# Random features: new orders on all engines, and the small constant of the denominators added by ScalarE

**Profile.** How to read it: one execution, slowest core, us unless ns; L and a number is a source line. 1 busy time by engine, 2 the same in 40 slices (tenths; PEclk the granted TensorE clock), 3 DMA queues, 4 the chain that set the end, 5 groups by cost and what they waited for, 6 DMA issues and landing times. The chain is left out here.

```text
span 1740.6 us, 54083 instructions
## 1 busy us (share of the span) xinstructions
PE 1627.7 (94%) x17861; PEld 1109.8 (64%) x17861; DVE 1487.1 (85%) x3284; ACT 1299.6 (75%) x3588; POOL 1155.0 (66%) x1143
## 2 busy tenths in 40 slices
PE   5888888869999999999999997999999999998997
PEld 3555555536777777767765654777777777775664
DVE  4888888888999999999967767899999999996996
ACT  5888888848889898898972225989989989985221
POOL 2566666667777777777762325777777777775664
PEclk9999999999999999999999999999999999999999
DMA  3211111111111111111123321111111111113442
GB/s 122 66 49 48 48 48 48 44 48 42 35 43 44 33 42 45 33 42 45 34 59 94 97 60 41 43 38 42 39 39 42 38 40 42 36 41 86 113 123 85
DMA packets 201097, 94.04 MB, mean 54 GB/s; under 512 B 82578, under 2 KB 192060, under 8 KB 201020
## 3 DMA queue, kind: packets, MB, share of 16 engines
q1 hardware_dynamic: 201020, 93.06, 20.2%
HBM read 51.00 MB, written 25.23 MB: 44 GB/s over the span
## 5 line engine op out<-in xcount | busy, mean ns | idle before, releaser
L877 ACT ACTIVATE pr<-banks,nb,rr 128x128 f32<-128x128 f32 x1024 | 456.2, 464 | 5.8 <-DVE nb L946 5.7
L778 POOL TENSOR_TENSOR rr<-ss,half_neg 128x16 f32<-128x16 f32 x128 | 374.3, 2924 | 19.1 <-POOL ss L775 17.1
L795 POOL TENSOR_TENSOR pr<-pr,rl 128x512 f32<-128x512 f32 x256 | 266.2, 1040 | 101.8 <-DVE rl L908 101.8
L916 DVE TENSOR_REDUCE ss<-sq 128x16 f32<-128x1024 f32 x128 | 156.1, 1220 | 80.6 <-ACT sq L826 66.9
L1247 ACT ACTIVATE f_g<-banks,b_s 128x512 f32<-128x512 f32 (+1 forms) x96 | 65.9, 686 | 200.9 <-PE banks L1331 192.7
L877 ACT ACTIVATION_READ_ACCUMULATOR pr<-banks,nb,rr 128x1 f32 x1024 | 215.6, 211 | 0.0
L924 DVE TENSOR_REDUCE mx<-banks 128x8 f32<-128x1024 f32 x128 | 156.0, 1219 | 9.2 <-PE banks L1053 8.5
L786 POOL TENSOR_TENSOR krot<-ka,rr 128x512 f32<-128x512 f32 x128 | 135.0, 1054 | 22.3 <-POOL rr L778 11.6
L868 ACT COPY pT<-banks 128x512 f32<-128x512 f32 x128 | 75.1, 587 | 96.0 <-PE banks L1005 96.0
L1005 PE MATMUL banks<-ident,pr 128*128 128x128 f32 x1024 | 140.6, 280 | 5.9 <-POOL pr L795 5.9
L1053 PE MATMUL banks<-kT,qT 64*64 64x128 f32 x2048 | 140.8, 277 | 0.0
(11 more groups left out here) (125 smaller groups left out, 4217.9 us busy)
## 6 DMA issues: line engine op xcount, KB each, us to landing
ve<-vt SPq DMA_DIRECT2D x128, 128.0 KB, 2.2
hs<-y_d SPq DMA_DIRECT2D x128, 64.0 KB, 2.0
yt<-y_d SPq DMA_DIRECT2D x64, 128.0 KB, 2.1
y_d<-yn SPq DMA_DIRECT2D x64, 128.0 KB, 2.0
f_h<-y_d SPq DMA_DIRECT2D x128, 64.0 KB, 2.0
f_y<-y_d SPq DMA_DIRECT2D x64, 128.0 KB, 2.2
xa<-in_L_attn_x SPq DMA_DIRECT2D x32, 128.0 KB, 2.2
xr<-in_L_attn_x SPq DMA_DIRECT2D x32, 128.0 KB, 2.1
```

Source lines behind the costliest of these rows:

```text
L778: nc.gpsimd.tensor_tensor(rr[:, r, :], ss[:, r, :], half_neg[:], ALU.pow).then_inc(T["rr"], 1)
L795: nc.gpsimd.tensor_tensor(pr[:, e], pr[:, e], rl[:, e].unsqueeze(2).broadcast_to([P, UH, P]), ALU.mult).then_inc(T[("ne", "no")[e]], 1)
L877: a = nc.scalar.activation(pr[:, e, j, :], bank[e][:, j * P:(j + 1) * P], ACT.Exp, bias=nb[:, X.t, UH * e + j:UH * e + j + 1], scale=rr[:, ...
L916: nc.vector.tensor_reduce(ss[:, 2 * X.p + X.t, :], sq[:].rearrange("p (h d) -> p h d", d=DH), AX.X, ALU.add).then_inc(T["ss"], 1)
```

**Starting point.**

| what | value |
|---|---|
| time, median of 3 | 1743.16 us (1741.21 to 1743.65) |
| profiled execution, its time | 1742.71 us |
| its span | 1740.6 us |
| PE busy | 1627.7 us, 94% |
| VectorE (DVE) busy | 1487.1 us, 85% |
| ScalarE (ACT) busy | 1299.6 us, 75% |
| GpSimd (POOL) busy | 1155.0 us, 66% |
| first and last start of L593 (32 batches) | 24.3 and 351.4 us |
| DVE busy from 160 to 200 us | 35.14 of 40 us |

**Computes.**

```python
def feature_map(x, rf):                       # x: b h n d
    proj = einsum('bhnd,fd->bhnf', x, rf) / sqrt(64)
    return exp(proj - norm(x, axis=-1, keepdims=True))

# q, k, v from the normalized x and w_qkv
qf, kf = feature_map(q, rf), feature_map(k, rf)
kv = einsum('bhnf,bhnd->bhfd', kf, v)
z = 1 / (einsum('bhnf,bhf->bhn', qf, kf.sum(2)) + 1e-6)
o = einsum('bhnf,bhfd->bhnd', qf, kv) * z[..., None]
```

**Change tried.** ScalarE computes a_rd as the Identity of the denominators with the constant as its bias, between the k exponentials and the squares, and a new semaphore rr tells of the reciprocal. The normalization of a later batch (a_xn) moves on VectorE from ahead of a_kvT to behind xn2; its transposes on TensorE move to the end of the step, and their copy on ScalarE too. GpSimd makes the masked q and k of the next batch at the end of a step, ahead of a_yo, and no longer at the start of the next one.

```diff
--- before.py
+++ after.py
@@ -113,6 +113,7 @@
         ident_b = sb("ident_b", [P, P], BF16)
         zrow = sb("zrow", [B, D])
         half_neg = sb("half_neg", [P, 16])
+        eps_a = sb("eps_a", [P, 1])
         tabs = sb("tabs", [P, 4, TPB, DH])
         masks_f = sb("masks_f", [P, TPB, UH * P])
         masks = sb("masks", [P, TPB, UH * P], BF16)
@@ -214,6 +215,7 @@
             nc.gpsimd.affine_select(out=ident[:], in_=ident[:], compare_op=ALU.not_equal, fill=1.0, base=0,
                                     pattern=[[-1, P]], channel_multiplier=1).then_inc(set_c, 1)
             nc.gpsimd.memset(half_neg[:], -0.5).then_inc(set_c, 1)
+            nc.gpsimd.memset(eps_a[:], EPS_A).then_inc(set_c, 1)
 
         def setup_vector(dve):
             nc.vector.memset(zrow[:], 0.0).then_inc(set_id, 1)
@@ -265,7 +267,7 @@
 
         def setup_done(eng):
             eng.wait_ge(set_done, N_SET)
-            eng.wait_ge(set_c, 3)
+            eng.wait_ge(set_c, 4)
             eng.wait_ge(w_in, n_w[0])
 
 
@@ -308,7 +310,7 @@
 
         A = {k: sem("A_" + k) for k in (
             "x_in0", "x_in1", "st", "mv", "ve", "rs", "xn", "xT_ps", "xT", "qk_ps", "v_ps", "sq", "v", "ss_ps",
-            "ss", "nrm", "qkm", "xn2", "kf_ps", "kf", "qf_ps", "qf", "kv_ps", "kv", "o_ps", "rd", "o", "oT_ps", "oT", "w_ps",
+            "ss", "nrm", "qkm", "xn2", "kf_ps", "kf", "qf_ps", "qf", "kv_ps", "kv", "o_ps", "rd", "rr", "o", "oT_ps", "oT", "w_ps",
             "y", "xr_in0", "xr_in1", "kvT_ps", "kvT", "rs_xn", "mv2", "mv3", "st2", "ve2", "rs2", "yn", "x1", "st3", "ve3", "rs3", "yo", "out0", "out1")}
 
         only_a.close()
@@ -458,13 +460,6 @@
             p = par_of(i, odd)
             k = i - 2
             n = i - 3
-            if on.now:
-                pool.wait_ge(A["sq"], i + 1)
-                until(pool, A["xn2"], 2 * i)
-                for a in range(2):
-                    j = nc.gpsimd.tensor_tensor(qkm[:, a], qkT[:],
-                                                hones[:, P + 4 + a:P + 5 + a].broadcast_to([P, 2 * N]), ALU.mult)
-                j.then_inc(A["qkm"], 1)
             if on.last and part in (None, 1):
                 pool.wait_ge(A["yn"], n + 1)
                 pool.wait_ge(A[f"xr_in{1 - p}"], 16 * half_count(n))
@@ -476,6 +471,13 @@
                 inv_std(pool, a_ve3[:], a_rs3[:], a_mv3[:, :, 1], A["mv3"], n + 1, A["ve3"], A["rs3"])
             if on.pre:
                 inv_std(pool, a_ve[:], a_rs[:], a_mv[:, :, 1], A["mv"], i + 4, A["ve"], A["rs"])
+            if on.ahead:
+                pool.wait_ge(A["sq"], i + 2)
+                until(pool, A["xn2"], 2 * i + 2)
+                for a in range(2):
+                    j = nc.gpsimd.tensor_tensor(qkm[:, a], qkT[:],
+                                                hones[:, P + 4 + a:P + 5 + a].broadcast_to([P, 2 * N]), ALU.mult)
+                j.then_inc(A["qkm"], 1)
             if on.last and part in (None, 2):
                 pool.wait_ge(A["rs3"], n + 1)
                 apart(pool)
@@ -504,10 +506,6 @@
                     e = nc.scalar.copy(vaug[:, p, t, :, 0, :],
                                        bank[7][:, N + t * P:N + (t + 1) * P].rearrange("p (j e) -> p j e", e=16))
                 e.then_inc(A["v"], 1)
-            if on.next:
-                act.wait_ge(A["xT_ps"], i + 3)
-                until(act, A["v_ps"], i + 1)
-                nc.scalar.copy(a_xT[:, p], bank[6][:, 0:N]).then_inc(A["xT"], 1)
             if on.now:
                 nc.scalar.activation(a_exp[:], half_neg[:, 0:1], ACT.Exp)
                 act.wait_ge(A["kf_ps"], i + 1)
@@ -517,11 +515,20 @@
                                          psA[g].rearrange("p (c t n) -> p c t n", c=2, t=TPB), ACT.Exp
                                          ).then_inc(A["kf"], 1)
 
+            if on.behind:
+                act.wait_ge(A["o_ps"], n + 1)
+                until(act, A["rr"], n)
+                nc.scalar.activation(a_rd[:], bank[7][:, N:2 * N], ACT.Identity, bias=eps_a[:, 0:1]).then_inc(A["rd"], 1)
             if on.ahead:
                 act.wait_ge(A["qk_ps"], i + 2)
                 nc.scalar.activation(a_sq[:], bank[4][:], ACT.Square)
                 until(act, A["qkm"], i + 1)
                 nc.scalar.copy(qkT[:], bank[4][:]).then_inc(A["sq"], 1)
+            if on.next:
+                act.wait_ge(A["xT_ps"], i + 3)
+                until(act, A["v_ps"], i + 1)
+                nc.scalar.copy(a_xT[:, p], bank[6][:, 0:N]).then_inc(A["xT"], 1)
+
         def a_pe(pe, i, on, odd=True):
             p = par_of(i, odd)
             n = i - 1
@@ -571,12 +578,6 @@
                     m = nc.tensor.matmul(bank[7][:, N + t * P:N + (t + 1) * P], a_xT[:, p, t * P:(t + 1) * P],
                                          wT[:, 2, :], start=True, stop=True)
                 m.then_inc(A["v_ps"], 1)
-            if on.next:
-                pe.wait_ge(A["rs_xn"], i + 3)
-                until(pe, A["xT"], i + 2)
-                for t in range(TPB):
-                    m = nc.tensor.transpose(bank[6][:, t * P:(t + 1) * P], a_xn[:, t, :], ident[:])
-                m.then_inc(A["xT_ps"], 1)
             if on.ahead:
                 pe.wait_ge(A["xT"], i + 2)
                 until(pe, A["nrm"], i + 1)
@@ -608,6 +609,12 @@
                             m = nc.tensor.matmul(bank[7][32 * c:32 * c + 32, a * N:(a + 1) * N], kvb[:, a, c, r, :],
                                                  qf[:, 2 * c + r, :], start=(r == 0), stop=(r == 1))
                 m.then_inc(A["o_ps"], 1)
+            if on.next:
+                pe.wait_ge(A["rs_xn"], i + 3)
+                until(pe, A["xT"], i + 2)
+                for t in range(TPB):
+                    m = nc.tensor.transpose(bank[6][:, t * P:(t + 1) * P], a_xn[:, t, :], ident[:])
+                m.then_inc(A["xT_ps"], 1)
 
         def a_dve(dve, i, on, odd=True, part=None):
             p = par_of(i, odd)
@@ -616,21 +623,11 @@
             l = i - 3
             if on.tail and part in (None, 0):
                 dve.wait_ge(A["o_ps"], k + 1)
-                nc.vector.tensor_scalar(a_rd[:], bank[7][:, N:2 * N], EPS_A, None, ALU.add).then_inc(A["rd"], 1)
-                dve.wait_ge(A["rd"], 2 * k + 1)
-                nc.vector.reciprocal(a_rr[:], a_rd[:]).then_inc(A["rd"], 1)
-                dve.wait_ge(A["rd"], 2 * k + 2)
+                dve.wait_ge(A["rd"], k + 1)
+                nc.vector.reciprocal(a_rr[:], a_rd[:]).then_inc(A["rr"], 1)
+                dve.wait_ge(A["rr"], k + 1)
                 until(dve, A["w_ps"], k)
                 nc.vector.tensor_tensor(a_oT[:], bank[7][:, 0:N], a_rr[:], ALU.mult).then_inc(A["o"], 1)
-            if on.next:
-                dve.wait_ge(A["rs"], i + 3)
-                until(dve, A["xT_ps"], i + 2)
-                for t in range(TPB):
-                    j = normal(a_xn, xa[:, p], a_mv, a_rs, t)
-                    if t == TPB - 1:
-                        j.then_inc(A["rs_xn"], 1)
-                dve.wait_ge(A["rs_xn"], i + 3)
-                dve.sem_inc(A["xn"], 1)
             if on.behind:
                 dve.wait_ge(A["kvT_ps"], n + 1)
                 until(dve, A["kv_ps"], n)
@@ -666,6 +663,15 @@
                     nc.vector.scalar_tensor_tensor(out=xn2[:, p, a].rearrange("p q n -> p (q n)"), in0=nrm[:],
                                                    scalar=hones[:, P + 5 - a:P + 6 - a], in1=qkm[:, a],
                                                    op0=ALU.mult, op1=ALU.add).then_inc(A["xn2"], 1)
+            if on.next:
+                dve.wait_ge(A["rs"], i + 3)
+                until(dve, A["xT_ps"], i + 2)
+                for t in range(TPB):
+                    j = normal(a_xn, xa[:, p], a_mv, a_rs, t)
+                    if t == TPB - 1:
+                        j.then_inc(A["rs_xn"], 1)
+                dve.wait_ge(A["rs_xn"], i + 3)
+                dve.sem_inc(A["xn"], 1)
             if on.tail and part in (None, 1):
                 dve.wait_ge(A["y"], k + 1)
                 until(dve, A["rs2"], k)
```

**Effect.** Run time stayed within half a per cent, down by 0.47%.

| what | before | after |
|---|---|---|
| time, median of 7 each | 1743.09 us (1740.08 to 1743.65) | 1733.41 us (1731.41 to 1736.49) |
| span of the profiled execution | 1740.6 us | 1730.6 us |
| one step of the random-feature stage, mean of 22 | 10.59 us | 10.35 us |

The ratio of the times is 0.9953, with a 95% interval from 0.9942 to 0.9965: faster by 0.5%, 9.7 us between the medians. The time lies within the forecast range, near its slow end; of the 19 us that were forecast, about half came.

The account below looks back on a forecast made before the run. VectorE's queue was taken to bound the 10.59 us random-feature step, with ScalarE's loop the other limit after; both near 9.9 us, 0.7 less in about 29 of 32 steps, 20 us off 1743: 1724 us expected, between 1714 and 1737.

Parts of the forecast that it names:

- VectorE's queue bounds the stage: Random-feature stage: VectorE, idle only 0.31 us before the addition, was taken to set the 10.59 us step.
- taking out the constant and the idle time leaves 9.82 us or less: VectorE's queue per step: 10.59 less 0.31 idle and 0.46 for the addition with its gap, about 9.82 us.
- a possible bonus: VectorE's moved normalization might get faster with the masking on GpSimd gone from beside it, leaving less than 9.82 us.
- the fill and drain gain little: Steps at the start and end of the stage: little gain, with about 29 of 32 steps gaining.
- 29 steps gain 0.7 us each: Random-feature stage: about 29 of 32 steps each 0.7 us shorter, 20 us off 1743.
- the 9.9 that was forecast: Random-feature step after the change: VectorE's and ScalarE's loops both come near 9.9 us.
- the normalization is better behind xn2: VectorE's normalization, 1.33 us, moves from ahead of xn2 to behind it, where TensorE has work anyway.
- the constant on VectorE costs 0.46 us a step: VectorE's addition to the denominators: 0.42 us, 0.46 with its gap, taken off its queue each step.
- ScalarE's loop of 10.02 us, or some 0.3 less: ScalarE, from xn2 to nrm's hand-over: 10.02 us, some 0.3 less where today's q-projection wait hides the constant.
- The ways to slower: Table loads for the Identity, 60 us more, 1800 us; transposes delaying q projections, nearer no change; slower given 0.09.
- table load: ScalarE: if Identity needs another function table, two 1.3 us loads a step, loop about 12.5 us, 1800 us total.
- The transposes ahead of the q projections: TensorE: transposes could delay the q projections by more than ScalarE's slack, nearer to no change; same given 0.07.

**Why the prediction was right only in part.**

**The main cause of the outcome.** In the changed kernel the step of the random-feature stage is set by a loop over GpSimd. It runs from VectorE's xn2 over the normalization and the statistics behind it to GpSimd's inverse roots and its masking of q and k. From there it goes back to VectorE's other normalization, from a_y to a_y2, which ends 0.33 us behind the masking in every middle step, and to xn2 again: 3.72 + 3.01 + 2.04 + 0.33 + 1.20 = 10.30 us. VectorE's reciprocal, and with it the constant that the change took away, is not on this loop. GpSimd's operations held two of VectorE's instructions back: a_y2, 0.69 us long before, took 1.47 and 1.12 us, which used up what VectorE had saved ahead of it, and xn2, which is on the loop, went from 1.42 to 1.88 or 2.01 us beside the residual addition. With that addition made to wait until VectorE was through with xn2 and the normalization behind it, and nothing else altered, the time fell from 1733.4 to 1718.9 us and the step to 9.83.

**Where the 9.7 us come from.** In 22 middle steps the mean went from 10.59 to 10.35 us: 5.2 us. The masking now starts 3.01 us behind the first inverse root and not 4.59, since a_yo, GpSimd's last normalization, no longer stands between; but the moved normalization and xn2's stretch put 1.30 us more ahead of the inverse roots (3.72 us from xn2 to them, 2.42 before). The two make 0.28 us, the difference of 10.30 and 10.58. The rows before the change fit the same loop: a_xn ended some 0.1 us behind the first of the two masking instructions in each step, and 2.42 + 4.59 + 1.12 + 2.45 = 10.58. No run separates it there from VectorE's queue, so what set the step before is argued and not shown.

**That VectorE's queue bounds the stage, and that taking out the constant and the idle time leaves 9.82 us or less: the step that failed.** The sum was 10.59 - 0.31 - 0.46, with every other instruction at its old length. The lengths moved: a_xn fell by 0.74 us, as it no longer meets the masking, which was foreseen as a possible bonus. But the masking did not vanish, it went elsewhere, and there it met a_y2 (0.78 us more in the step from 163.81 us), and the residual addition met xn2 (0.46 more). 9.82 - 0.74 + 0.78 + 0.46 = 10.32, and 10.30 was measured. In the next step a_y2 grew by only 0.43 us, VectorE stood idle for the 0.33 us that this leaves, around the reciprocal, and the step was 10.30 us again: the queue gives way, and the loop over GpSimd does not. The question that was not asked is what each GpSimd operation would run beside in its new place; GpSimd stood in none of the ways to a smaller gain.

**That the fill and drain gain little, and 29 steps gain 0.7 us each: wrong in both, and luck in the sum.** The 22 middle steps gained 0.24 us each, and the steps around them gave 4.6 of the 9.8 us by which the stage ends earlier in the two profiles; 1.9 of these lie in the first step, where TensorE's granted clock fell to 1.2 GHz for a stretch before the change and not after it. So the time came to lie inside the forecast range with a third of the forecast gain in the middle steps. That the step was 9.83 us with the residual addition delayed, close to the 9.9 that was forecast, is luck too: GpSimd's loop sets it there.

**How they hold each other: shown by the lengths.** In one step the first of the two a_y2 instructions took 1216 ns and the second 333, while the masking's two took their 1041 ns each; the first ended 0.08 us after the second masking did. The residual addition, begun behind the first xn2, took 1260 ns and not 723, and the second xn2 1210 and not 750. The reciprocal kept its 1.75 us, also where the masking began 0.71 us before its end. The Trainium skill, page "SBUF — State Buffer", section "Who interferes with whom", says that VectorE and GpSimd share a pair of SBUF ports, that one of them holds it for a whole instruction while the other fully blocks, and that VectorE needs it for copies and scalar operations in a two-port mode and, against a GpSimd instruction that reads SBUF, for a second SBUF input. By that rule xn2, with two SBUF inputs, can be held, a_y2 and a_xn can be where they run in a two-port mode, and the reciprocal, with one input, is not held outside such a mode; the trace agrees with 1210 beside 750 ns, 1216 beside 333 ns and 1.75 us unchanged. No run here kept GpSimd's work beside a form of a_y2 that needs no such port, so the port itself is not shown by an experiment; that the work beside it is the cost is, since with GpSimd's three wide operations cut to a few columns both instructions returned to 0.59 and 1.42 us and the kernel to 1718.5 us.

**That the normalization is better behind xn2: right, but not by itself.** With it alone put back ahead of a_kvT, the kernel took 1752.0 us, 18.5 more than the changed one; some of that was TensorE at 1.2 GHz for a stretch in about every fourth step. But with this move alone, the constant on VectorE and the masking late, it took 1744.6 us, no gain at all: the masking then stood behind a_yo, and a_y2 was held for 2.05 us in at least every second step.

**That the constant on VectorE costs 0.46 us a step: not in the changed kernel.** With VectorE adding it again the kernel took 1734.4 us against 1733.4, since a_y2 came later, met less of the masking and ended 0.33 us behind it as before. Likewise the masking's old place alone cost nothing measurable, 1734.9 us. Either of the two suffices, and both undone lose everything; their worth doesn't add.

**ScalarE's loop of 10.02 us, or some 0.3 less: right in size.** With GpSimd's operations narrow, xn2 waited 0.5 us for the root nrm and the step closed at 9.74 us. In the first steps of the changed kernel, where the residual addition does not yet stand beside xn2, xn2 waited as long for nrm and a step took 9.75 us. The constant took 0.47 us on ScalarE, 0.42 had been assumed. The copy of the transposed tile, which the change also put into this loop, had been left out; the wait for the q projections that vanished made up for it. In the middle steps of the changed kernel this loop was not the limit: nrm ended 0.24 us before xn2.

**The ways to slower.** The Identity brought no table load: ScalarE's timeline has two loads a step as before. The transposes ahead of the q projections delayed nothing, as ScalarE had the constant, the squares and two copies to do meanwhile and began the q exponentials without a wait.

**What to carry to other kernels.**

When an order is changed, give every GpSimd operation its new neighbours on VectorE before summing a queue: a queue without idle time may still hold a microsecond of waiting inside its instructions, and it shows only as a longer "mean ns" of the same shape. Look at one instruction's least and most length beside the other engine's start times. Then look at its end: if it keeps its distance from the end of the other engine's instruction while its start moves, as a_y2 did (0.33 us behind the masking, begun 0.90, 1.25 or 1.44 us after it), the other engine sets the time, and nothing saved ahead of it will show. If an operation of GpSimd has slack, as the residual addition here, a wait that makes it later can be worth more than the change that was being measured: 14.5 us against 9.7.

**What was not expected of the hardware.**

An instruction of VectorE that was ready 0.14 us before one masking instruction ended did not run between that and the next, but behind both: a_y2 was ready at 171.44, the first masking instruction ended at 171.58, and the first a_y2 ended 0.08 us after the second. In the kernel with the normalization moved alone, each of its two instructions took about 1.06 us beside two masking instructions of 1.04. There a_y2 also began some 0.15 us ahead of the masking in six of 20 steps read, and took 1.32 us in four of them, held by the first masking instruction alone, and 2.26 us in two. In the changed kernel the residual addition begins 0.07 or 0.08 us behind xn2 in each middle step; in some it takes 1.26 us and xn2 1.88, in others 0.72 and xn2 2.01. So the order of the starts does not tell who gets in first at such a change-over. What decides it stays open.

With the normalization back in its old place the granted clock of TensorE fell from 2.4 to 1.2 GHz for a part of 5 of 21 steps (0.83 from 90 to 100 us and 0.54 from 97 to 100, with TensorE busy 8.37 of the 10 us), and each of these steps took 12.1 us and not 10.69.
